# The order of copies, routes and low halves ahead of the page loop, and the tail's sums made by TensorE in PSUM

## The diff under test

In the stages ScalarE makes the high halves of chunks 0 to 3 at the start of the second stage, of chunk 4 in the third, and of 5 to 7 at the start of the drain. The rest of the first route goes from the fourth stage to its end and to the drain, for all engines. The store that blanks `paged` is issued by SyncE behind the expert weights and no more by GpSimd; two scalings of the identity and a list of row numbers are made by GpSimd ahead of the first pair's root. The low halves are spread otherwise over the drain. In the tail VectorE adds only the two returned rows (`both`); TensorE adds `x1` by matmuls with the identity into the same PSUM region, straight and turned, and the sums are read from PSUM. The parts with `x1` are made ahead of the returned rows, most of them twice (the first set is overwritten), in place of 24 matmuls on weights that only kept TensorE busy. TensorE's order in the tail is written out by pair.

```diff
-HIGH_AT = {1: (0, 1, 2), 2: (3, 4, 5), 3: (6, 7)}
+HIGH_AT = {1: (0, 1, 2, 3), 2: (4,), 3: (5, 6, 7)}
...
         yk = gb[:, :, :, :].rearrange("p b k n -> p (b k n)")[:, 0:2 * B * P].rearrange("p (b k n) -> p b k n", k=2, n=P)
-        x2, x2T, z3, xhat = x_tok, xT, f, x1
+        both, x2T, z3, xhat = x_tok, xT, f, x_tok
         adapt, h3 = (w0_flat[0:A3 + 1, (PAGES + i * B) * P:(PAGES + (i + 1) * B) * P].rearrange("a (b n) -> a b n", n=P) for i in range(2))
...
                 sp.dma_start(wraw[:, c, :, :], d["expert_weights"][c, :, :, :]).then_inc(S(f"w2_in{c}"), 16)
+            sp.wait_ge(S("blank"), 3)
+            sp.dma_start(paged.rearrange("(j p) w -> p j w", p=P), blank[:, :, :]).then_inc(S("paged"), 16)
             sp.wait_ge(S("idx2"), 1)
...
-
-                pool.wait_ge(S("blank"), 3)
-                pool.dma_start(paged.rearrange("(j p) w -> p j w", p=P), blank[:, :, :]).then_inc(S("paged"), 16)
-
+                pool.wait_ge(S("ident_in"), 16)
                 g.tensor_scalar(ident_split[:, :], ident, SPLIT, None, ALU.mult).then_inc(S("idents"), 1)
...
                     with_bias(0)
+                    late_constants()
                 if n0 is not None:
...
                     style_affine(n2)
-                if s == 0:
-                    late_constants()
...
                     block0_gelu(1)
-                if nr is not None:
-                    row_high(nr)
-                    gates(nr)
+                if s == 1:
+                    for c in HIGH_AT[1]:
+                        split_high(c)
                 if n2 is not None:
...
                     block0_gelu(2 * s + 3)
-                if n0 is not None:
+                if s < NP - 1:
                     block1_mixed(n0)
-                for c in HIGH_AT.get(s, ()):
-                    split_high(c)
                 if n1 is not None:
                     block2_norm(n1)
+                if s == 2:
+                    for c in HIGH_AT[2]:
+                        split_high(c)
                 if n2 is not None:
                     block2_style(n2)
+            row_high(0)
+            gates(0)
+            for c in HIGH_AT[3][:1]:
+                split_high(c)
+            block1_mixed(3)
+            for c in HIGH_AT[3][1:]:
+                split_high(c)
...
             block2_scale(2)
-            split_low(0, 1)
+            split_low(0, 2)
             row_high(1)
...
             block2_norm(3)
-            split_low(1, 3)
+            split_low(2, 4)
             block2_scale(3)
             row_high(2)
-            split_low(3, 4)
+            split_low(4, 5)
             gates(2)
             block2_style(3)
-            split_low(4, 6)
+            split_low(5, 8)
             row_high(3)
-            split_low(6, 7)
+            split_low(8, 9)
             gates(3)
-            split_low(7, 4 * C)
+            split_low(9, 4 * C)
...
                 act.wait_ge(S("h3_ps"), g + 1)
-                a.activation(h3[0:A3, 2 * g:2 * g + 2, :], pair(4 + g)[0:A3], ACT.Gelu, bias=db[:, 0:1]).then_inc(S("h3"), 1)
+                a.activation(h3[0:A3, 2 * g:2 * g + 2, :], pair(g, 1)[0:A3], ACT.Gelu, bias=db[:, 0:1]).then_inc(S("h3"), 1)
...
                 for b in (2 * g, 2 * g + 1):
-                    ins = a.activation(xhat[:, b, :], r[:, b, :], ACT.Identity, bias=r3_b[:, b:b + 1], scale=rstd[:, 3, b:b + 1])
+                    ins = a.activation(xhat[:, b, :], pair(4 + g)[:, b % 2, :], ACT.Identity, bias=r3_b[:, b:b + 1], scale=rstd[:, 3, b:b + 1])
                 ins.then_inc(S("xhat"), 1)
...
                     block0_down(2 * n0 + 1)
-                if nr is not None:
-                    route_logits(nr)
                 if n1 is not None:
...
                 if nr is not None:
-                    route_places(nr)
+                    block1_turn(3)
+                    route_logits(nr)
                 if s + 1 < NP:
...
-            block1_turn(3)
+            low_halves(0, 1)
             block1_mixed(3)
-            low_halves(0, 1)
+            low_halves(1, 2)
+            block1_step(3)
+            route_places(0)
             block2_turn(2)
-            block1_step(3)
             route_logits(1)
-            low_halves(1, 2)
+            low_halves(2, 3)
             route_places(1)
-            low_halves(2, 3)
+            low_halves(3, 4)
             block2_turn(3)
             route_logits(2)
-            low_halves(3, 4)
+            low_halves(4, 5)
             route_places(2)
-            low_halves(4, 6)
+            low_halves(5, 7)
             route_logits(3)
-            low_halves(6, 7)
+            low_halves(7, 8)
             route_places(3)
             adapter_parts()
-            low_halves(7, 9)
+            low_halves(8, 9)
...
             mm(page_ps, cnt[:, 0:1], ident).then_inc(S("page_ps"), 1)
+            low_halves(9, 11)
...
                 t.transpose(bank[4][0:B * E2, 0:P], share[:, 2, :, :].rearrange("p b e -> p (b e)"), ident).then_inc(S("share_ps"), 1)
+                low_halves(11, 12)
                 pe.wait_ge(S("shareT"), 1)
...
             output_bias()
-            low_halves(9, 4 * C)
+            low_halves(12, 4 * C)
             stay_awake(3, bank[3])
...
             page_steps(step)
-            stay_awake(10, bank[1])
             adapter()
-            stay_awake(14, bank[1])
+
+            def first_part_turned(n, closed):
+
+                for b in range(2):
+                    mm(pair(n)[:, b, :], x1[:, 2 * n + b, :], ident, start=b == 0, stop=closed and b == 1)
+
+            def first_part(n, closed):
+
+                mm(pair(4 + n).rearrange("p b n -> p (b n)"), ident, x1[:, 2 * n:2 * n + 2, :].rearrange("p b n -> p (b n)"), stop=closed)
+
+            pe.wait_ge(S("y"), PAGES)
+            for n in (1, 2, 3):
+                first_part_turned(n, True)
+                first_part(n - 1, True)
+            pe.wait_ge(S("adapt"), 1)
+            first_part_turned(0, False)
+            first_part(0, False)
+            for n in (1, 2, 3):
+                first_part_turned(n, False)
+                first_part(n, False)
             def block3_turn(n):
-                pe.wait_ge(S("x2"), n + 1)
-                if n == 0:
-                    pe.wait_ge(S("adapt"), 1)
+                pe.wait_ge(S("both"), n + 1)
                 for b in range(2):
-                    ins = t.transpose(pair(n)[:, b, :], x2[:, 2 * n + b, :], ident)
+                    ins = mm(pair(n)[:, b, :], both[:, 2 * n + b, :], ident, start=False, stop=b == 1)
                 ins.then_inc(S("x2T_ps"), 1)
+
+            def block3_straight(n):
+
+                mm(pair(4 + n).rearrange("p b n -> p (b n)"), ident, both[:, 2 * n:2 * n + 2, :].rearrange("p b n -> p (b n)"),
+                   start=False, stop=False)
...
                 pe.wait_ge(S("x2T"), n + 1)
-                mm(pair(4 + n)[0:A3].rearrange("a b n -> a (b n)"), dWT[:, :], x2T[:, 2 * n:2 * n + 2, :].rearrange("p b n -> p (b n)")
+                mm(pair(n, 1)[0:A3].rearrange("a b n -> a (b n)"), dWT[:, :], x2T[:, 2 * n:2 * n + 2, :].rearrange("p b n -> p (b n)")
                    ).then_inc(S("h3_ps"), 1)
...
                 for b in range(2):
-                    ins = mm(pair(n)[:, b, :], h3[:, 2 * n + b, :], adapt[:, 2 * n + b, :])
+                    ins = mm(pair(4 + n)[:, b, :], h3[:, 2 * n + b, :], adapt[:, 2 * n + b, :], start=False, stop=b == 1)
                 ins.then_inc(S("o3_ps"), 1)
...
             block3_turn(0)
-            for n in range(NP + 2):
-                if n + 1 < NP:
-                    block3_turn(n + 1)
-                if n >= 2:
-                    block3_up(n - 2)
-                if n < NP:
-                    block3_down(n)
+            block3_straight(0)
+            block3_turn(1)
+            block3_down(0)
+            block3_straight(1)
+            block3_turn(2)
+            block3_down(1)
+            block3_up(0)
+            block3_straight(2)
+            block3_turn(3)
+            block3_down(2)
+            block3_up(1)
+            block3_straight(3)
+            block3_down(3)
+            block3_up(2)
+            block3_up(3)
...
                     block0_sum(n0)
-                if nr is not None:
-                    route_choose(nr)
                 if s == 0:
...
                     block0_norm(n0)
-                if nr is not None:
-                    row_low(nr)
-                    row_gate(nr)
-                if n1 is not None:
+                if n1 is not None and s < NP - 1:
                     block1_update(n1)
...
                     block1_turned(n0)
+                if s == NP - 1:
+                    block1_update(n1)
                 if n2 is not None:
...
                 if nr is not None:
-                    route_slots(nr)
+                    route_choose(nr)
                 if s == 1:
...
+            route_rest(0)
             block2_moments(2)
...
```

(12 more changed lines are left out.)

## The program it belongs to

```python
# block 0, by sample b with expert e = itok_B_0_7[b]
h = gelu(x @ Wi[e] + bi[e]);  r = h @ Wo[e] + bo[e] + x
x = layernorm(r) * gamma[e] + beta[e]
# block 1: a step of a stencil on the 128 x 128 grid
df = -(grad_0(A0*x) + grad_1(A1*x)) + 0.5*(grad2_0(B0*x) + grad2_1(B1*x) + mixed derivatives of B2*x)
x1 = maximum(x + df * dt[b], 0)
# block 2: norm over features, norm over tokens, style by subject, top-2 of 8 experts
h = style(norm_tokens(layernorm(x1) * ln_g + ln_b), subject[b])
gates, idx = top_k(softmax(h @ router_w), 2)           # gates are then normalized
y = sum over the 2 experts e of gate * (relu(h @ w1[e] + b1[e]) @ w2[e] + b2[e])
x2 = x1 + y
# block 3: adapter of width 32, expert d = itok_B_0_15[b]
hid = gelu(x2 @ down_W.T + down_b)
hid = hid @ expert_W[d].T + expert_b[d] + domain_emb[d]
out = layernorm(hid @ up_W.T + up_b + x2) * ln_gamma + ln_beta
```

## The kernel as it stood

| | |
|---|---|
| time, median of 3 (lowest to highest) | 156.85 us (156.59 to 157.05) |
| the profiled execution | 156.62 us, span 154.8 us |
| busy: PE, DVE, ACT, POOL | 117.2, 93.9, 68.6, 76.2 us |
| granted TensorE clock, 40 to 48 us | 0.74 of 2.4 GHz |
| granted TensorE clock, 80 to 88 us | 0.59 of 2.4 GHz |
| granted TensorE clock, 94.5 to 143 us | 1.00 of 2.4 GHz |
| granted TensorE clock, 148 to 154.8 us | 0.50 of 2.4 GHz (no matmuls) |
| page loop, first matmul | at 94.49 us |

### Profiler output for the unedited kernel

One profiled execution on the slowest core, in us unless ns is written; L12 is line 12 of the kernel. 1 busy time (PEld: TensorE's weight loads), 2 busy tenths in 40 slices (PEclk: granted clock), 3 DMA queues, 4 the chain that ended last, 5 costly groups with the idle time before them and its releaser, 6 DMA issues.

```text
span 154.8 us, 3052 instructions
## 1 busy us (share of the span) xinstructions
PE 117.2 (76%) x986; PEld 88.0 (57%) x986; DVE 93.9 (61%) x356; ACT 68.6 (44%) x153; POOL 76.2 (49%) x112
## 2 busy tenths in 40 slices
PE   0498779898629765869839999799999998968700
PEld 0277769887529462423312445699989986624400
DVE  3750065598627769984763003887888785166992
ACT  3009551477861582935210353556465555005420
POOL 8101019888614348677773000157787877400460
PEclk9999999999965999977995599999999999999955
DMA  2998999999960001101111399011010111181013
GB/s 45 344 317 321 407 397 402 405 337 296 122 98 0 0 0 37 34 17 52 56 52 34 72 185 138 5 53 37 35 55 34 54 52 38 51 236 35 0 34 102
DMA packets 20864, 19.31 MB, mean 125 GB/s; under 512 B 11313, under 2 KB 17618, under 8 KB 20850
## 3 DMA queue, kind: packets, MB, share of 16 engines
q1 hardware_dynamic: 14130, 13.60, 30.8%
q0 software_dynamic: 1632, 4.11, 7.9%
q10 hardware_dynamic: 5088, 1.43, 4.1%
HBM read 12.99 MB, written 4.63 MB: 114 GB/s over the span
## 4 chain that ended last, share of the span: by engine, by line
PE 34%; DVE 28%; issue 10%; DMA 9%; ACT 8%; POOL 7%; SPq 2%; DVEq 1%; POOLq 0%
PE bank L642 32%; DVE sb_tX L1254 5%; DVE sb_hlo L1259 5%; DMA sb_gb<-in_layer_rows 4%; ACT sb_w_high L528 4%; DVE sb_stats L1037 2%; DMA sb_gb<-returned 2%; POOL sb_rstd L344 2%; DMA returned<-sb_w,sb_page_ends 1%; POOL sb_tX L380 1%; DMA sb_idx_raw<-in_itok_B 1%; DVE sb_mv L1040 1%; DVE sb_idx_t L974 1%; POOL paged L387 1%; ACT sb_hTs L514 1%
## 5 line engine op out<-in xcount | busy, mean ns | idle before, releaser
L446 POOL DMA_INDIRECT returned<-sb_w,sb_page_ends x23 | 26.1, 1134 | 24.6 <-ACT sb_w L599 19.1
L1254 DVE SCALAR_TENSOR_TENSOR sb_tX<-bank,sb_side 128x512 f32<-128x512 f32 x23 | 15.9, 691 | 15.9 <-PE bank L642 15.4
L344 POOL TENSOR_TENSOR sb_rstd<-sb_veps,sb_minus_half 128x2 f32<-128x2 f32 x16 | 11.4, 710 | 25.6 <-DVE sb_veps L1044 25.5
L593 ACT ACTIVATE sb_hhi<-sb_tX 128x512 f16<-128x512 f32 x23 | 14.5, 631 | 15.4 <-DVE sb_tX L1254 15.3
L642 PE MATMUL bank<-sb_wraw,sb_ident_split 128*128 128x512 f32 x32 | 20.3, 723 | 0.0
L642 PE MATMUL bank<-sb_w_high,sb_hhi 128*128 x92 | 16.8, 221 | 3.1 <-DVE sb_hlo L1259 3.1
L642 PE MATMUL bank<-sb_page_room,sb_w_high 128*128 128x128 f16 x184 | 17.7, 219 | 0.3 <-ACT sb_w_low L566 0.3
L566 ACT ACTIVATE sb_w_low<-bank 128x512 f16<-128x512 f32 x16 | 9.4, 594 | 18.5 <-PE bank L642 18.5
L403 POOL DMA_INDIRECT paged<-sb_rows,sb_slots x14 | 13.9, 993 | 5.5 <-issue 3.6
L642 PE MATMUL bank<-sb_w_low,sb_hhi 128*128 x92 | 16.6, 219 | 0.0
L642 PE MATMUL bank<-sb_w_high,sb_hlo 128*128 x92 | 16.6, 220 | 0.0
(11 more groups left out here) (185 smaller groups left out, 255.2 us busy)
## 6 DMA issues: line engine op xcount, KB each, us to landing
sb_w<-in_layer_weights SPq DMA_DIRECT2D x8, 514.0 KB, 6.0
sb_wraw<-in_expert_weights SPq DMA_DIRECT2D x8, 512.0 KB, 11.1
sb_gb<-in_layer_rows SPq DMA_DIRECT2D x8, 192.0 KB, 6.4
paged<-sb_page_room POOLq DMA_DIRECT2D x1, 1495.0 KB, 17.1
sb_x_tok<-in_x SPq DMA_DIRECT2D x4, 128.0 KB, 4.5
sb_gb<-returned SPq DMA_DIRECT2D x2, 256.0 KB, 4.1
sb_gb<-returned ACTq DMA_DIRECT2D x2, 256.0 KB, 4.5
out<-sb_f SPq DMA_DIRECT2D x4, 128.0 KB, 1.9
```

What stands on the lines that cost most here:

```text
L344: g.tensor_tensor(rstd[:, which, two], veps[:, which, two], minus_half[:, :], ALU.pow).then_inc(S(f"rstd{which}"), 1)
L446: g.indirect_dma_start(returned, bass.IndirectOffsetOnAxis(ap=page_ends[:, j, 0:1], axis=0), yrow[:, j, :], None).then_inc(S("returned"), 16)
L593: a.activation(hhi[:, j % DEEP, :, :], hid[:, j % DEEP, :, :], ACT.Relu).then_inc(S("hhi"), 1)
L1254: done(v.scalar_tensor_tensor(hid[:, j % DEEP, :, :], up_ps[j % DEEP][:, :].rearrange("p (c n) -> p c n", c=C), 1.0 / SPLIT, bias.unsqueez ...
```

## On the chip

The kernel now needs 3.4% more time.

The changed kernel took 162.35 us (median of four; 160.75 to 164.70), the kernel before 156.72 us (155.56 to 157.05) beside it. The ratio is 1.034, 95% interval 1.023 to 1.045: slower. Medians are of all executions, but every ratio leaves out those that took over 1.5% longer than the fastest of the same kernel. The profiled execution of the changed kernel took 163.06 us with a span of 161.3 us, 6.5 us more than the span before.

What follows compares the result with a forecast made beforehand. The drain was taken to set the page loop's start, with TensorE waiting for ScalarE's last low-half copy, then GpSimd's scatters and the transposes taking over. 156.85 - 6 - 0.6 = 150.2, 150.5 us likeliest, range 146.5 to 155.5.

Steps and rivals of the forecast that it cites:

- The step that failed: Drain before the page loop: three high halves (2.94 us) and the first route's rest come in, waits go, TensorE ready at 84 to 87 us.
- the waits of 1.61 us for the shares: In the drain: a TensorE wait of 1.61 us, claimed to go with the change.
- the stretch at the lower clock: In the drain: slow TensorE matmuls, 2.08 us for one pair of f32 matmuls, claimed to go.
- partly hidden: In the drain: three last high halves (2.94 us of ScalarE) and the first route's rest, claimed to cost less than their length.
- TensorE's readiness: End of TensorE's drain work before the page loop, put at 84 to 87 us.
- some 3 were forecast: In the drain: the 1.61 us wait and the lower-clock stretch go, some 3 us together.
- The forecast's step from 94.5 to 88 us: Start of the page loop: from 94.5 us to near 88, written as a gain of 6 us.
- GpSimd's root of the second pair: Second stage: paged store's issue (1.74 us) and scalings leave GpSimd's way, removing some 1.6 us on the path.
- The idle 3.95 us in the fourth stage: TensorE waits there for styled tokens behind three high halves (2.94 us); 3 to 4 us of it claimed to go.
- The side that was named: ScalarE waits for expert weights ahead of the third pair's GELUs, drain copies and routes wait on each other: 158.5 us; slower 0.11.
- The limit that did not come: Before the page loop: GpSimd's scatters and the transposes (from 84.39 for 9.16 us) take over, GpSimd served 2 to 3 us earlier.
- The tail: After the loop: VectorE loses four 0.42 us sums and an add, TensorE gains a matmul per pair; gain 0.6 us.

## Looking back

### Why the prediction was wrong

The prediction was 150.5 us with 84% for faster; the kernel took 162.35 us beside 156.72.

**The main cause.** The change put two small ScalarE items behind ones that wait for another engine, and TensorE or VectorE wait for these small items. The copy of the last pair's mixed product (0.37 us) went behind the third pair's norm, the second pair's style, the first route's row copy and tanh, and a high half: TensorE waited 4.98 us for it. The last route's tanh (0.20 us) went behind a low-half copy whose matmuls came later on TensorE: VectorE waited 3.71 us, and TensorE then 3.27 us for the page count. With the tanh alone moved ahead the kernel took 157.49 us (beside 155.94 of the kernel before, ratio 0.998), with the mixed copy alone moved back 155.55 us (beside 155.21, ratio 0.997), both no different from the kernel before. With both moved it took 153.17 us (beside 155.94), 1.8% faster than the kernel before (ratio 0.982, interval 0.976 to 0.989), where the changed kernel had a ratio of 1.034. The page loop started at 100.3, 95.3, 93.0 and 90.0 us in these four kernels, and at 94.5 before; kernels with the same lists up to the loop differ by up to 1.2 us in this.

**The step that failed** was the drain: the prediction let the waits of 1.61 us for the shares and the stretch at the lower clock go, took the added route and high halves as "partly hidden", and put TensorE's readiness at 84 to 87 us. It was 100 us. It summed work and took waits away from each engine's list, without asking for each new position what stands ahead of it in the same list. The drain, from TensorE's first low half to the page loop, took 51.5 us instead of 42.1; 6.7 us of the 9.4 are added idle time of TensorE (16.0 against 9.3). In the other 2.7 us TensorE was at work, on matmuls that had stood in the stages before or at the lower clock; how they divide was not measured. The waits for the shares (0.99 and 1.61 us) did go, but the lower clock stayed: the f32 matmuls of one low half took 2.07 us behind the page count, and 2.08 us there with both items moved. Even then TensorE idled 9.5 us in the drain, and from the last pair's mixed product to the loop it took 41.0 us against 42.7 before, 1.7 us less where some 3 were forecast; the loop started at 90.0 us, not near 88. (The forecast's step from 94.5 to 88 us is 6.5 us, where it wrote 6.)

**Steps that held, in part.** The stages did become shorter. GpSimd's root of the second pair came 1.4 us earlier (forecast 1.6; in six profiles of kernels with the same lists up to there, 1.4 to 3.1). The idle 3.95 us in the fourth stage went. Together the two were to give 4.6 to 5.6 us. TensorE made its first low half of the drain at 48.77 instead of 52.36 us, 3.6 us earlier, but the last pair's mixed product, which stood ahead of it before and stands behind it now, came only 2.0 us earlier (1.4 to 3.5 in the six profiles). So the gain of the stages was smaller than forecast; the late GELUs below stand on this path. It is what the kernel with both items moved keeps.

**The side that was named.** The prediction's strongest way to be slower had two parts. One was right: low-half copies and routes wait on each other. The other happened but was not the cause: ScalarE, with four high halves ahead of the third pair's GELUs, waited for the expert weights (1.19 us ahead of the fourth), the GELUs began at 32.43 instead of 29.03 us and TensorE idled 3.53 us. The kernel with both items moved has the same order of GELUs and high halves and is faster than before. What the GELUs would gain ahead of the high halves was not run. The price, 158.5 us, was 4 us too low.

**The limit that did not come.** GpSimd was to be served 2 to 3 us earlier, and its scatters and the transposed loads were then to bound the loop's start. Neither came. With both items moved the first scatter of tokens stood at 58.01 us and the first transposed load at 85.34 us, against 57.41 and 84.39 us before, so no earlier. And the loop's first matmul, at 89.95 us there, waited 0.28 us for a low-half copy on ScalarE, as in every profile but that of the 232.87 us execution, and not for a page.

**The tail** was forecast 0.6 us shorter and was 0.7 us longer, 19.9 against 19.1 us from the last scatter of results to VectorE's last result (19.6 to 20.0 us in four kernels with the new tail). VectorE did lose its sums, but its first three sums had come 1.34 us apart before, while its moments now come 2.26, 1.82 and 1.75 us apart, each of the first three pairs behind a wait for TensorE, which makes turn, straight, down and up for a pair: the limit changed engines. The prediction named the added matmul but gave it no size of its own. In the row where one pair's four items follow one another they start 0.53 to 0.64 us apart, against 0.44 us for the parts with `x1` ahead of them; what makes the difference was not tested.

**The clock.** Whether the new tail is less exposed to it is not shown. With the old tail in the changed drain, the granted clock was 0.50 from 150 to 160 us (1.2 GHz) in a profiled execution of 166.83 us; with both items moved and the old tail it was 0.50 from 140 us on, in one of 154.13 us. Faster executions of these two kernels (163.08 and 151.62 us) have no profile, and the same old tail had 0.82 in the kernel before. In the changed kernel TensorE was busy for 6.84 of the 7.5 us from 131.0, and for 9.48 of the 9.5 us behind them, with the granted clock at 1.00 until 148 us. In the drain, the lower clock stood behind long idle times: 0.61 at 57 to 62 us, right behind the 4.98 us wait. The Trainium skill, in "TensorE: Matmul & The Clock Gate", section "What's actually happening", says that this clock is set by how busy the array has been recently and has the levels 1.2 and 2.4 GHz. The changed kernel's trace agrees, with the rows of one f32 low half at 2.07 us behind the idle time and at 1.02 us later. The Trainium skill, in "TensorE: Matmul & The Clock Gate", section "Loop structure matters more than you think", advises matmuls that follow one another while other engines work. The parts with `x1` ahead of the returned rows do that here, at the granted clock of 1.00.

### What to carry to other kernels

When the order of an in-order engine's list is changed, take each small item that another engine waits for, and ask what now stands ahead of it and what that waits for; a 0.2 us tanh behind a copy that waits for TensorE cost 5 us of the loop's start. A sum of busy times and removed waits says nothing of such circles, so follow one chain through all lists, from the last stage to the loop. Measure a phase from an event that keeps its place in the list, or moved work looks like saved time. When adds are moved from one engine into another's matmuls, compare the time per pair of the receiving engine, at the pace it has between waits, with that of the giving one.

### What the hardware showed that was not expected

The same tail took 19.1 us in the kernel before and 22.4 us behind two other drains, with nothing in it changed: its granted clock was 0.82 (140 to 150 us) in the one and 0.50 in the others. These are single profiled executions, and what decides between the two was not found. Single executions of one kernel also spread more here than their ratio to the kernel before lets one think: ten of the kernel with the tanh ahead lay between 154.47 and 159.26 us. And one execution of the kernel with the mixed copy moved took 232.87 us, with TensorE busy 208.5 us instead of 117.4. Its low halves have the length of the lower clock throughout (1.99 to 2.17 us against 1.02), while its profile gives a granted clock of 1.00.
